# Self attention: softmax sums per token folded into the gates, and expert masking as scaled copies on ScalarE

**Profile.** The page is one execution under the profiler, slowest core; times in us unless marked ns, Lnnn a source line. Parts: engine busy times, 40 slices in busy tenths (PEclk is TensorE's granted clock), DMA queues, the critical chain, the costliest instruction groups (busy, mean ns, idle before and its releaser), DMA issues. The chain is left out here.

```text
span 2791.2 us, 34947 instructions
## 1 busy us (share of the span) xinstructions
PE 2370.3 (85%) x12992; PEld 1462.6 (52%) x12992; DVE 1906.8 (68%) x3187; ACT 1071.1 (38%) x1484; POOL 1071.1 (38%) x636
## 2 busy tenths in 40 slices
PE   5999999999999697999999999999998566565756
PEld 3556556655655575655565565556554433332433
DVE  6997898898786676566556655664663567667575
ACT  4555455445453101444434444443443222212222
POOL 3421221222221001655455545454664125444265
PEclk9999999999999787999999999999999678777788
DMA  3000000000000214000000000000000100000000
GB/s 108 12 1 23 16 1 24 16 1 1 16 1 1 61 45 126 13 1 1 23 16 1 1 23 16 1 1 16 1 1 1 56 8 1 0 23 1 15 1 23
DMA packets 62626, 48.54 MB, mean 17 GB/s; under 512 B 12226, under 2 KB 61954, under 8 KB 62466
## 3 DMA queue, kind: packets, MB, share of 16 engines
q1 hardware_dynamic: 62468, 46.40, 5.5%
HBM read 38.01 MB, written 8.39 MB: 17 GB/s over the span
## 5 line engine op out<-in xcount | busy, mean ns | idle before, releaser
L436 POOL TENSOR_TENSOR cross_acc_pool<-cross_acc_pool,cross_probs 128x1024 f32<-128x1024 f32 x192 | 464.3, 2418 | 167.3 <-ACT cross_probs L517 153.2
L422 POOL TENSOR_TENSOR latent_KR<-latent_rot 128x256 f32<-128x256 f32 x128 | 175.9, 1374 | 608.7 <-DVE latent_rot L628 608.7
L634 DVE TENSOR_REDUCE cross_part<-cross_ring 128x1 f32<-128x512 f32 x512 | 322.4, 682 | 102.0 <-PE cross_ring L771 101.9
L517 ACT ACTIVATE cross_probs<-cross_scores 128x1024 f32<-128x1024 f32 x256 | 256.4, 1025 | 171.8 <-PE cross_scores L803 168.1
L517 ACT ACTIVATE latent_probs<-latent_scores 128x1024 f32<-128x1024 f32 x256 | 247.6, 1019 | 87.2 <-PE latent_scores L799 87.2
L663 DVE TENSOR_TENSOR latent_acc_dve<-latent_acc_dve,latent_probs 128x1024 f32<-128x1024 f32 x192 | 257.9, 1343 | 10.0
L819 PE MATMUL cross_outT<-cross_probs,cross_VN 128*64 128x512 f32 x1024 | 251.7, 613 | 0.0
L819 PE MATMUL latent_outT<-latent_probs,latent_VN 128*64 128x512 f32 x1024 | 247.9, 605 | 0.7 <-DVE latent_probs L649 0.7
L1426 PE MATMUL self_ring<-self_KH,self_QH 64*128 64x512 f32 x128 | 57.0, 546 | 205.6 <-DVE self_part L1302 155.1
L436 POOL TENSOR_TENSOR cross_acc_pool<-cross_probs 128x1024 f32<-128x1024 f32 x32 | 76.2, 2381 | 299.0 <-PE cross_ring L831 263.0
L771 PE MATMUL cross_ring<-cross_KH,cross_QH 64*128 64x512 f32 x512 | 153.1, 475 | 40.4 <-DVE cross_newt L670 23.4
(11 more groups left out here) (296 smaller groups left out, 5772.2 us busy)
## 6 DMA issues: line engine op xcount, KB each, us to landing
latent_C<-in_ctx_dram SPq DMA_DIRECT2D x4, 1024.0 KB, 6.5
cross_C<-in_ctx_dram SPq DMA_DIRECT2D x4, 1024.0 KB, 6.6
latent_XN<-in_x_dram SPq DMA_DIRECT2D x4, 512.0 KB, 3.9
latent_WRAW<-in_L_xattn_Wkv_dram SPq DMA_DIRECT2D x16, 128.0 KB, 2.4
latent_X<-in_x_dram SPq DMA_DIRECT2D x4, 512.0 KB, 3.8
x_after<-latent_X SPq DMA_DIRECT2D x4, 512.0 KB, 2.9
experts_raw<-in_L_ffn_expert_w_dram SPq DMA_DIRECT2D x1, 2048.0 KB
experts_XN<-x_after SPq DMA_DIRECT2D x4, 512.0 KB, 4.0
```

Source lines behind the costliest of these rows:

```text
L422: nc.gpsimd.tensor_tensor(KR[:, 2 * t:2 * t + 2, :], rot1s[n % 2][:, :, :], rot2s[n % 2][:, :, :], ALU.add)\
L436: nc.gpsimd.tensor_tensor(acc_pool[:, :, :], first[:, :, :], probs[g % PROBS][:, :, :], ALU.add)\
L517: nc.scalar.activation(probs[g % PROBS][:, :, :], scores[g % 2][:, :, :], ACT.Exp, scale=SCALE)\
L634: nc.vector.reduce_max(part[:, qt, h, i:i + 1], bank[:, :], AX.X).then_inc(taken, 1)
```

**Timings so far.**

| | before |
|---|---|
| runs | 2787.18, 2789.59 and 5590.0 us; median 2789.59 us |
| profiled execution | time 2793.12 us, span 2791.2 us |
| busy share of the span | PE 85%, PEld 52%, DVE 68%, ACT 38%, POOL 38% |
| mean granted TensorE clock | 0.927 |

**Task.**

```python
q = (x @ Wq).reshape(b, t, h, dh).transpose(0, 2, 1, 3)
k = (x @ Wk).reshape(b, t, h, dh).transpose(0, 2, 1, 3)
gl_v = (x @ Ws).reshape(b, t, h, e)
wv = _topk_mask(gl_v, 2) * jax.nn.sigmoid(gl_v)
xv = jnp.einsum('btd,edk->btek', x, Wv)
v = jnp.einsum('bthe,btek->bhtk', wv, xv)
scores = jnp.einsum('bhid,bhjd->bhij', q * scale, k)
probs = jax.nn.softmax(scores, axis=-1)
attn = jnp.einsum('bhij,bhjd->bihd', probs, v)
mask_o = _topk_mask((x @ Wd).reshape(b, t, h, e), 2)
out = jnp.einsum('bthe,bthk,ekd->btd', mask_o, attn, Wo)
```

**Patch.** The softmax sums are made token by token: for each of 4 tiles of tokens and 2 heads TensorE takes the sum of the exponentials as weights and one column of ones as the moving side, so that a step's sums are 8 columns with tokens on the partitions. VectorE takes their reciprocal (8 elements) and multiplies it into the gates of the step (40 elements); the logarithm, the exponential, the Newton step and the scaling of the output are gone. The masking on GpSimd is replaced by 40 activations of 64 elements per step on ScalarE, each with one gate as its scale; GpSimd keeps one or two additions of 4 x 320 elements per step, two steps behind. The plan has four parts per step: the scores are made in the first two, the products with the values in the second and the last, two maxima stand in each part, and the ranking of the experts is cut into five items. The last step's adding is all on VectorE.

```diff
@@ self_plan
-    steps, parts = B * NP, KT // 2
+    steps, parts = B * NP, 4
...
+            for d in range(parts):
+                put(front, s, d, *maxima[2 * d:2 * d + 2])
+            for d, mixes in ((0, (0, 1, 2)), (3, (3, 4))):
+                put(late if d else before, s, d, *[("vmix", s + 1, e) for e in mixes])
         if s + 2 < steps:
             put(tail, s, 0, ("K", s + 2))
+            put(tail, s, 2, ("q", s + 2))
         if s:
-            put(tail, s, 0, ("sum", s - 1))
-            put(tail, s, 1, ("norm", s - 1))
...
+            front[s * parts].insert(0, ("recip", s - 1))
+            put(tail, s, 1, ("back", s - 1), ("mask", s - 1, 0))
+            put(tail, s, 2, ("mask", s - 1, 1))
+            put(late, s, 3, ("mask", s - 1, 2))
+        if s > 1:
+            put(late, s, 0, ("mask", s - 2, 3))
+        put(late, s, 0, ("add", s, 1))
+        if s > 1:
+            put(late, s, 1, ("mix", s - 2))
+        put(before, s, 2, ("add", s, 3))
...
+        put(tail, s, 3, ("sum", s))
+        if s + 1 < steps:
+            put(tail, s, 3, ("shift", s + 1))
...
+    for s in range(steps):
+        n = s * parts
+        plan += front[n] + [("S", s, 0), ("S", s, 1)] + before[n] + tail[n] + late[n]
+        plan += front[n + 1] + [("S", s, 2), ("S", s, 3), ("AV", s, 0), ("AV", s, 1)] + before[n + 1] + tail[n + 1] + late[n + 1]
+        plan += front[n + 2] + before[n + 2] + tail[n + 2] + late[n + 2]
+        plan += front[n + 3] + [("AV", s, 2), ("AV", s, 3), ("evac", s)] + before[n + 3] + tail[n + 3] + late[n + 3]
@@ mix (GpSimd; VectorE for the last step)
-            for t in tiles:
-                ops.tensor_tensor(masked[:, t, :, :, :], natural[s % 2][:, t, :, :].unsqueeze(1).broadcast_to([P, EXPERTS, 2, DH]),
-                                  gates[:, t, :, :].unsqueeze(3).broadcast_to([P, EXPERTS, 2, DH]), ALU.mult).then_inc(done, 1)
...
+            eng.wait_ge(rows_masked, QT * (s + 1))
+            ops.tensor_tensor(by, by if p else masked[s % 2][:, :, :, 1, :], masked[s % 2][:, :, :, 0, :], ALU.add).then_inc(done, 1)
             if p:
...
+                eng.wait_ge(done, base + 1)
+                ops.tensor_tensor(by, by, masked[s % 2][:, :, :, 1, :], ALU.add).then_inc(done, 1)
@@ ScalarE
-                    nc.scalar.activation(lnsum[:, :], bank[:, :], ACT.Ln).then_inc(ln_done, 1)
-                    act.wait_ge(ln_done, s + 1)
-                    nc.scalar.activation(guess[:, :], lnsum[:, :], ACT.Exp, scale=-1.0).then_inc(guessed, 1)
...
+                elif kind == "mask":
+                    _, s, t = item
+                    if t == 0:
+                        act.wait_ge(*freed(("back", s)))
+                        act.wait_ge(scales_made, s + 1)
+                        if s >= 2:
+                            act.wait_ge(mix_steps, mix_before[s - 1])
+                    for e in range(EXPERTS):
+                        for h in range(2):
+                            last = nc.scalar.activation(masked[s % 2][:, t, e, h, :], natural[s % 2][:, t, h, :], ACT.Identity,
+                                                        scale=scaled[s % 2][:, t, h, e:e + 1], bias=0.0)
+                    last.then_inc(rows_masked, 1)
@@ VectorE
-                    nc.vector.tensor_tensor(newt[:, :], total[:, :], guess[:, :], ALU.mult).then_inc(free[unit["sum", s] % BANKS], 1)
...
+                    nc.vector.reciprocal(recip[:, :, :], total[:, 0:2 * QT].rearrange("p (t h) -> p t h", h=2))\
+                      .then_inc(free[unit["sum", s] % BANKS], 1)
...
+                    nc.vector.tensor_tensor(scaled[s % 2][:, :, :, :], gates,
+                                            recip[:, :, :].unsqueeze(3).broadcast_to([P, QT, 2, EXPERTS]), ALU.mult)\
+                      .then_inc(scales_made, 1)
@@ TensorE
-                    for acc in (acc_dve, acc_pool):
+                    for t in range(QT):
                         for h in range(2):
-                            last = nc.tensor.matmul(bank[HEAD[h], :], ones[:, :], acc[:, h, :], start=acc is acc_dve,
-                                                    stop=acc is acc_pool)
+                            at = 2 * t + h
+                            for acc in (acc_dve, acc_pool):
+                                last = nc.tensor.matmul(bank[:, at:at + 1], acc[:, h, t * P:(t + 1) * P], ones[:, 0:1],
+                                                        start=acc is acc_dve, stop=acc is acc_pool)
```

More of the change, by code:

```diff
@@ L846, in self_plan @@
 def self_plan(B, NP, KT):
-    steps, parts = B * NP, KT // 2
-    front, between, mid, tail, late = ([[] for _ in range(steps * parts)] for _ in range(5))
+    steps, parts = B * NP, 4
+    front, before, tail, late = ([[] for _ in range(steps * parts)] for _ in range(4))
     def put(where, s, d, *items):
@@ L855, in self_plan @@
         b, p = divmod(s, NP)
+        more = b + 1 < B
         if s + 1 < steps:
             maxima = [("max", s + 1, qt, h) for qt in range(QT) for h in range(2)]
[L858 to L863, removed]
+            for d in range(parts):
+                put(front, s, d, *maxima[2 * d:2 * d + 2])
+            for d, mixes in ((0, (0, 1, 2)), (3, (3, 4))):
+                put(late if d else before, s, d, *[("vmix", s + 1, e) for e in mixes])
@@ L879, in self_plan @@
-        more = b + 1 < B
+            front[s * parts].insert(0, ("recip", s - 1))
[8 more added lines that the diff above has]
+        put(before, s, 2, ("add", s, 3))
         if p == 0 and more:
             put(front, s, 0, ("load", b + 1))
-        if p == 1:
+        if p == 1 and more:
+            for ch in range(2):
+                put(tail, s, 1 + ch, ("turn", b + 1, "x", ch, 0))
+            put(tail, s, 3, ("gate", b + 1, 0), ("gate", b + 1, 1))
@@ L883, in self_plan @@
+        if p == 2:
             if more:
-                for ch in range(2):
-                    put(tail, s, 1, ("turn", b + 1, "x", ch, 0))
-        if p == 2:
+                put(tail, s, 0, ("gate", b + 1, 2), ("gate", b + 1, 3), ("sigm", b + 1))
+                for j in range(EXPERTS):
+                    put(late, s, 1 + j // 2, ("rank", b + 1, j))
+                put(late, s, 3, ("gates", b + 1))
             if b:
[L888 to L893, removed]
@@ L894, in self_plan @@
-        if p == 3 and b < B:
+                for t in range(QT):
+                    put(tail, s, 1 + t // 2, ("mixT", b - 1, t))
+                    put(tail, s, 3, ("out", b - 1, t))
+                put(late, s, 3, ("store", b - 1))
+        if p == 3:
             put(front, s, 0, ("xload", b))
+        put(tail, s, 3, ("sum", s))
+        if s + 1 < steps:
+            put(tail, s, 3, ("shift", s + 1))
     for b in range(1, B):
@@ L899, in self_plan @@
         for k, item in enumerate(items):
-            late[first + k * 3 // len(items)].append(item)
+            late[first + k * parts // len(items)].append(item)
     plan = [("load", 0), ("wload",), ("gload",)] + norm_items(False, 0, KT)
@@ L905, in self_plan @@
     plan += [("max", 0, qt, h) for qt in range(QT) for h in range(2)]
[L906 to L913, removed]
-    last = steps - 1
[L915 to L924, removed]
+    plan += [("gate", 0, t) for t in range(QT)] + [("sigm", 0), ("shift", 0)] + [("rank", 0, j) for j in range(EXPERTS)]
+    plan += [("gates", 0), ("K", 1), ("q", 1), ("wsplit", 2), ("wsplit", 3)] + [("vmix", 0, e) for e in range(EXPERTS)]
+    for s in range(steps):
[4 more added lines that the diff above has]
+        plan += front[n + 3] + [("AV", s, 2), ("AV", s, 3), ("evac", s)] + before[n + 3] + tail[n + 3] + late[n + 3]
+    last = steps - 1
+    plan += [("recip", last), ("back", last), ("mask", last - 1, 3), ("mix", last - 1)]
+    plan += [("mask", last, t) for t in range(QT)] + [("mix", last)]
+    plan += [("mixT", B - 1, t) for t in range(QT)] + [("out", B - 1, t) for t in range(QT)] + [("store", B - 1)]
     return plan
@@ L940, in self_layer @@
     POOL_ADDS, DVE_ADDS = len(BY_POOL) - 1, len(BY_DVE) - 1
-    POOL_LAST = (0,)
     plan = self_plan(B, NP, KT)
@@ L958, in self_layer @@
     mix_before = [0]
-    for s in range(steps):
-        mix_before.append(mix_before[-1] + (len(POOL_LAST) if s == steps - 1 else QT) * (3 if s % NP else 2))
+    for s in range(steps - 1):
+        mix_before.append(mix_before[-1] + (2 if s % NP else 1))
     ctx = ExitStack()
@@ L978, in self_layer @@
         acc_dve, acc_pool = sb("acc_dve", [P, 2, NQ]), sb("acc_pool", [P, 2, NQ])
-        lnsum, guess, newt = sb("lnsum", [P, NQ]), sb("guess", [P, NQ]), sb("newt", [P, NQ])
+        recip, scaled = sb("recip", [P, QT, 2]), [sb(f"scaled{i}", [P, QT, 2, EXPERTS]) for i in range(2)]
         VN = [sb(f"VN{i}", [P, QT, 2, DH]) for i in range(2)]
@@ L983, in self_layer @@
         natural = [sb(f"natural{i}", [P, QT, 2, DH]) for i in range(2)]
-        masked, joined = sb("masked", [P, QT, EXPERTS, 2, DH]), sb("joined", [P, QT, EXPERTS, DH])
```

(112 more changed lines are left out.)

**After the run.** Faster: a run takes 3.8% less time than it did.

The changed kernel takes 2683.14 us (2681.0 to 2683.68, three runs), against 2789.59 us: a ratio of 0.9621, 95% interval 0.9593 to 0.9649, 106 us less. One run of the kernel before, of 5590.0 us or twice the others, is left out of the comparison. The profiled execution has a span of 2681.4 us.

The account below looks back on a forecast made before the run. No engine is full; TensorE and VectorE take turns in self attention, some 530 of 2791 us. Gains of 30, 25 and 40 us, 95 less 10 of costs, give 85 us: 2705 us, between 2655 and 2765 us.

Parts of the forecast that it names:

- What bounds the kernel: Self attention, last layer's sixteen steps: no engine full, TensorE's weight loads for the maxima stand 158 us behind VectorE's reductions.
- The order, 40 us: Self attention steps: spreading the maxima over four parts and splitting value sums returns a quarter of the 158 us wait.
- Masking off GpSimd, 25 us: Self attention steps: without GpSimd's masking, VectorE's 64 additions gain 16 us, with the products about 25 us.
- Three VectorE operations gone, 30 us: Self attention steps: three 512-element VectorE operations go, small ones replace them; 1.8 us a step, 30 us in all.
- 5 us for the sums by token: Self attention steps on TensorE: a cost of 5 us for the sixteen weight loads of the token-by-token sums.
- 40 copies a step on ScalarE: Self attention steps: copies of 64 elements at 0.26 us, 170 us in all; ScalarE stays near 305 us, below VectorE.
- The end of the kernel, 5 us: After the last step: the ScalarE copies are exposed at the kernel's end, a cost of 5 us.
- The way to the slower side: Self attention: copies delay exponentials and high halves of K and Q, half their 170 us shows, about 2820 us; slower 0.09.

**Why the prediction was right in its total and wrong in its terms.**

The forecast was 2705 us, in a range of 2655 to 2765 us, and faster; the kernel takes 2683 us. The main cause is the new order of the items in a step: alone, with every sum, Newton step and mask of the kernel before left as it was, it took 2671.5 us, 118 us under the kernel before. All else in the change together costs some 12 us beside that. So the total came out near because two misses cancelled in part, which is luck: the order gave 78 us more than was forecast, and the rest lost 12 us where a gain of 45 us was forecast.

- **What bounds the kernel: right.** The prediction said that no engine is full and that TensorE and VectorE take turns, because the value sums stand in one block before the reductions that TensorE waits for. In the kernel before, the weight loads for the row maxima waited 157.9 us for those reductions; in the changed kernel they wait 2.1 us, and with the order alone 4.6 us. TensorE's busy share in the steps goes from 60% to 76% with the order alone, and to 89% in the changed kernel, which also has longer sums.
- **The order, 40 us: the step that failed by size.** The prediction expected a quarter of that wait back, a guess without a row behind it. The new order (two maxima in each of four parts, value sums cut into three and two, the softmax sum in its own step, the ranking in five pieces) removed nearly all of the wait, and alone gained 118 us. With the changed kernel's other parts the order is worth 83 us (masking on ScalarE) or 133 us (on GpSimd). Which of its pieces did it is not shown, nor how much of the 118 us comes with TensorE's granted clock, which rose from 0.79 to 0.86 in the steps.
- **Masking off GpSimd, 25 us: the mechanism exists, the gain does not.** In the kernel before, the 11 additions of 512 elements that met no GpSimd operation took 0.69 us each, and the 19 that met the masking 1.65 us on average. Over the whole change the additions fell from 1493 to 724 ns and the products of gates and values from 1194 to 690 ns, 82 us of VectorE's time. Of this, the masking's own share is smaller: put back on GpSimd in the new order, it made them 903 and 1038 ns, or 34 us more, and the kernel took 2682.0 us, no slower than 2683.1 us. In the old order, with the sums by token, taking the masking off GpSimd brought the kernel from 2815 to 2766 us. VectorE's time counts where TensorE waits for it, and the new order had taken that wait away; the two terms were added though the second paid only in the absence of the first.
- **Three VectorE operations gone, 30 us, and 5 us for the sums by token: the second term was mis-sized.** The operations did go, and the two that replace them take 0.41 us a step; no run has their gain by itself. But the sums by token keep TensorE busy 71.7 us instead of 30.8, and the granted clock falls to 0.50 while they run or just behind them; in a step where it fell while they ran, the scores behind them took 0.66 us for two products instead of 0.40. With sums over all partitions in their place (the gates then scaled by other sums) the kernel took 2646.5 us, 37 us less. That is also 25 us under the order alone: so much is the rest of the change worth without the sums by token, where 55 us were forecast. The prediction priced only sixteen weight loads a step, and neither the products' own time nor the clock.
- **40 copies a step on ScalarE: right in size, in part by luck.** The estimate was 0.26 us each and 170 us in all; measured are 249 ns and 159.5 us. The working extended the times of single longer activations, but a copy by itself takes 344 ns; it is the overlap of copies in a row, which the working did not have, that brings them to 249 ns. The Trainium skill's "ScalarE: Activation LUTs", What ACT_TABLE_LOAD costs, gives 186 ns plus 0.833 ns an element for an activation, 93 ns more for a scale read from memory, and says that activations in a row overlap by about 93 ns. An estimate by that page for 64 elements is 332 ns for one and 239 ns in a row; the trace agrees, with 344 and 249 ns.
- **The end of the kernel, 5 us: not seen.** The copies do stand bare there, for 12.1 us, but the end did not grow: from the end of the last exponential to the end of the span it was 38.9 us before and is 37.0 us.
- **The way to the slower side was not taken.** It was that the copies hold up the exponentials and the high halves of K and Q, for 2820 us. TensorE's weight loads for the products with the values waited 0.3 us in all for exponentials, and with the masking moved back to GpSimd the time was the same. ScalarE, busy 55% of the stage with the copies, had the room.

What stays open is how the 37 us divide between the 41 us of extra busy time and the lower clock; no run holds one without the other.

**What to carry to other kernels.**

Where two engines take turns with neither of them full, look first at what stands in program order between one engine's operation and the other's wait: breaking up that block gave 118 us here, while taking the masking off GpSimd, which made the block's operations faster, gave 49 us in the old order and nothing in the new. Gains on the same wait do not add, so price a second remedy in the profile that the first one leaves. And price what is added to the engine that the change will fill: here TensorE is 89% busy in the changed kernel, and 41 us more of sums on it, with the lower clock behind them, cost 37 us.

**What the runs showed of the hardware.**

- In the step that begins its sums at 2431 us, TensorE's granted clock fell from 0.97 to 0.50 while it was busy without a gap, during pairs of a weight load of 128 x 128 and a product with one moving column, and was still at 0.50 through the first scores that followed, some ten microseconds in all. The spacing of those pairs doubled with it (0.11 to 0.21 us each). In seven of 16 steps it fell during such pairs, in nine just behind them. An idle gap of 1.45 us stood before the pairs in the step shown; behind an equal gap of 1.46 us, with products of 512 columns in place of the pairs, the granted clock was 1.00 and two scores took 0.42 us, and the mean clock from 2250 to 2600 us was 0.89, not 0.80. The Trainium skill's "TensorE: Matmul & The Clock Gate", What's actually happening, says that the gate's two states follow how busy the array has been; a full row of busy time in the trace did not hold the clock up here.
- A GpSimd addition held a VectorE operation with two inputs in SBUF for the whole of its own length. In the changed kernel a VectorE compare of 192 elements, which takes 0.36 us in the kernel before, took 3.03 us and ended 0.2 us after GpSimd's piece of 2.90 us. First GpSimd's row, then VectorE's:

```profile
2386.25 2.90 POOL L1029 TENSOR_TENSOR self_mixed<-self_masked 128x1280 f32<-128x1280 f32 x1 [3.81 <-ACT self_masked L1208]
```

```profile
2386.33 3.03 DVE L1300 TENSOR_TENSOR self_over<-self_gated 128x192 f32<-128x192 f32 x1
2389.40 0.36 DVE L1302 TENSOR_TENSOR self_rank<-self_rank,self_over 128x192 f32<-128x192 f32 x1
```

The Trainium skill's "SBUF — State Buffer", Who interferes with whom, says that a VectorE instruction with two SBUF inputs contends with a GpSimd instruction that reads SBUF, as its second input comes through a shared read interface, and that the shared port pair is an exclusive lock. The trace agrees, with 3.03 us. Fusing GpSimd's additions into one piece made each meeting longer: VectorE's sum of exponentials went from 1524 ns on average to 2297 ns, and in the changed kernel the eight that met such a piece took 3.38 us on average, the eight that met none 1.22 us.
